# Eight heads weighed at a time and merged key and value tiles in a local-attention stack on eight cores

**Trace summary.** The page is one execution under the profiler, slowest core; times in us unless marked ns, Lnnn a source line. Parts: engine busy times, 40 slices in busy tenths (PEclk is TensorE's granted clock), DMA queues, the critical chain, the costliest instruction groups (busy, mean ns, idle before and its releaser), DMA issues. The chain is left out here.

```text
span 569.3 us, 10741 instructions; the slowest of 8 cores (563.6 to 569.3 us)
## 1 busy us (share of the span) xinstructions
PE 474.8 (83%) x3512; PEld 375.1 (66%) x3512; DVE 355.0 (62%) x1123; ACT 366.4 (64%) x985; POOL 314.9 (55%) x353
## 2 busy tenths in 40 slices
PE   1786666989899898989989898999989885678757
PEld 1654554777687777768777776777777764556546
DVE  3476556568766586666866687666875642367523
ACT  3476127678696777858796877959787671258411
POOL 1187067477747767477866777374865721127500
PEclk9878768899999899999999999999999997889769
DMA  7600073003342033602434033511334000310000
GB/s 222 219 2 1 1 248 129 13 6 112 116 159 88 0 113 117 241 6 51 123 110 187 6 112 117 203 43 38 117 94 184 7 1 6 129 73 2 1 1 20
DMA packets 13759, 48.65 MB, mean 85 GB/s; under 512 B 1940, under 2 KB 5384, under 8 KB 12168
## 3 DMA queue, kind: packets, MB, share of 16 engines
q1 hardware_dynamic: 13704, 47.96, 25.0%
HBM read 46.91 MB, written 0.26 MB: 83 GB/s over the span
## 5 line engine op out<-in xcount | busy, mean ns | idle before, releaser
L629 ACT ACTIVATE probs<-probs,nbias,qsc 128x128 f32<-128x128 f32 x192 | 92.6, 485 | 19.7 <-DVE nbias L463 19.4
L719 POOL TENSOR_TENSOR probs<-probs,rinv 128x512 f32<-128x512 f32 x48 | 58.6, 1221 | 79.1 <-DVE rinv L469 79.1
L704 POOL TENSOR_TENSOR qk_tok<-qk_tok,rot_tmp 128x512 f32<-128x512 f32 x48 | 65.3, 1361 | 30.5 <-DVE rot_tmp L425 30.5
L714 POOL TENSOR_TENSOR rn<-ssc,minus_half 128x8 f32<-128x8 f32 x48 | 79.6, 1658 | 4.0
L262 PE MATMUL ps_mm<-wh,xth 128*128 128x512 f32 x144 | 64.9, 451 | 9.1 <-DVE wl L531 7.9
L363 PE MATMUL ps_mm<-xnT,w 128*128 128x128 f32 (+1 forms) x528 | 65.4, 286 | 4.2 <-DVE xnT L500 4.2
L363 PEld LDWEIGHTS ps_mm<-xnT,w 128*128 128x128 f32 (+1 forms) x528 | 63.4, 199 | 6.6 <-issue 6.6
L417 DVE TENSOR_TENSOR qk_tok<-ps_mm,rope 128x512 f32<-128x512 f32 x48 | 33.1, 690 | 40.7 <-issue 30.0
L263 PE MATMUL ps_mm<-wl,xth 128*128 128x512 f32 x144 | 58.5, 406 | 0.0
L264 PE MATMUL ps_mm<-wh,xtl 128*128 128x512 f32 x144 | 57.9, 402 | 0.0
L457 DVE CUSTOM_DVE_ANT_0 probs<-ps_sim,mask 128x128 f32<-128x128 f32 x192 | 44.3, 286 | 19.0 <-PE ps_sim L278 14.4
(11 more groups left out here) (230 smaller groups left out, 1118.2 us busy)
## 6 DMA issues: line engine op xcount, KB each, us to landing
raw<-in_stack_w SPq DMA_DIRECT2D x30, 512.0 KB, 4.5
w<-in_stack_w SPq DMA_DIRECT2D x6, 1408.0 KB, 7.6
wo<-in_stack_w SPq DMA_DIRECT2D x6, 1024.0 KB, 5.0
w<-in_stack_w SPq DMA_DIRECT2D x6, 768.0 KB, 6.8
first_raw<-in_stack_w SPq DMA_DIRECT2D x6, 512.0 KB, 13.6
ffn_ints<-in_ffn_w SPq DMA_DIRECT2D x3, 768.0 KB, 7.4
raw<-in_c_w SPq DMA_DIRECT2D x3, 512.0 KB, 5.8
a_raw_w<-in_a_w SPq DMA_DIRECT2D x1, 768.0 KB, 9.0
```

The lines of the kernel that those rows point to most:

```text
L629: mm = sc.activation(probs[:, qd, c, :], probs[:, qd, c, :], ACT.Exp, bias=nbias[:, qd, c:c + 1], scale=qsc[:, s % 2, 4 * qd + c:4 * qd + ...
L704: gp.tensor_tensor(qk_tok[:, idx, :], qk_tok[:, idx, :], rot_tmp[:, i % 2, :], ALU.add).then_inc(qk_rotated, 1)
L714: gp.tensor_tensor(rn[:, s % 2, which, heads], ssc[:, s % 2, which, heads], minus_half[:], ALU.pow).then_inc(rn_ready[which], 1)
L719: gp.tensor_tensor(probs[:, qd], probs[:, qd], rinv[:, qd, :].unsqueeze(2).broadcast_to([P, 4, P]), ALU.mult).then_inc(normed, 1)
```

**Timings so far.**

| | us |
|---|---|
| median of 2 timed runs | 569.63 (568.04 to 571.22) |
| the profiled execution, its own time | 571.12 |
| its span on the slowest core (core 5) | 569.3 |
| spans of all cores | 563.6 to 569.3 |
| TensorE busy (matmuls) | 474.8 (83%) |
| ScalarE busy | 366.4 (64%) |
| VectorE busy | 355.0 (62%) |
| GpSimd busy | 314.9 (55%) |

**Computes.**

```python
for i in range(DEPTH):                       # DEPTH 6
    x = attn_layer(shift_tokens(x), Wqkv[i], q_scale[i], k_scale[i], Wo[i]) + x
    x = ffn_layer(shift_tokens(x), ln_g[i], ln_b[i], W1[i], b1[i], W2[i], b2[i]) + x

def attn_layer(x, Wqkv, qs, ksc, Wo):        # 16 heads of 64
    q, k, v = heads of (x @ Wqkv)
    q, k = l2norm(q) * qs, l2norm(k) * ksc
    q = q * cos * scale + rotate_half(q) * sin * scale
    k = k * cos / scale + rotate_half(k) * sin / scale
    # each window of 64 queries sees its own keys and those of the window before it
    sim = einsum('bhwie,bhwje->bhwij', q_windows, keys_of_two_windows) * 8.0
    attn = softmax(where(mask, -max, sim))
    out = einsum('bhwij,bhwje->bhwie', attn, values_of_two_windows)
    return out @ Wo
```

**Modification.** In the stack alone:

- Values are weighed and outputs projected for eight heads at a time: two groups in a half-step instead of four. ps_o is then filled whole, and the copy to oT is 128x512 instead of 128x256. Turning, scores, masks, exponentials and normalising stay in quads.
- Keys stand in one tile kT and values in v alone; kT0, kT1 and v_mixed become these two. The first tile of a layer writes its keys and values once; the second writes half of its values a second time, over the first half of the first tile's values.
- The factor 8 of the scores is no longer multiplied onto the inverse norms by VectorE (scale_queries); ScalarE squares the queries after a factor of 1/8, so the inverse norm comes out 8 times as large.
- The lists of jobs of all five engines are in another order.

```diff
 
 
 
-PE_ORDER = chain("""qk.0.1 qk.1.1 weigh.1.2 turn.2.2 qk.2.1 wo.0.2 weigh.2.2 turn.3.2 tr.0.1 wo.1.2 weigh.3.2 wo.2.2 wo.3.2
-    qk.3.1 tr.1.1 v.0.1 scores.0.1 tr.2.1 v.1.1 xnt.0.2 scores.1.1 hidden.0.2 hidden.1.2 hidden.2.2 tr.3.1
-    w2.0.2 turn.0.1 scores.2.1 xt.0.0 turn.1.1 weigh.0.1 scores.3.1""")
-DVE_ORDER = chain("""invert.2.2 low.3.1 qk.0.1 invert.3.2 qk.1.1 low.4.1 qk.2.1 wo.0.2 norm_keys.0.1 qk.3.1 row_stats.0.2
-    low.5.1 scale_queries.0.1 mask.0.1 norm_rows.0.2 xnt.0.2 mask.1.1 up.0.2 invert.0.1 norm_keys.1.1
-    up.1.2 low.1.0 low.0.-1 scale_queries.1.1 invert.1.1 w2.0.2 mask.2.1 xt.0.0 low.2.0 mask.3.1""")
-ACT_ORDER = chain("""move.0.2 xt.0.1 exp.2.2 move.1.2 qk.0.1 outputs.0.2 exp.3.2 qk.1.1 move.2.2 high.4.1 outputs.1.2 move.3.2
-    outputs.2.2 qk.2.1 outputs.3.2 high.5.1 tr.0.1 qk.3.1 high.2.0 tr.1.1 v.0.1 high.0.-1 tr.2.1 exp.0.1
-    v.1.1 gelu.0.2 high.1.-1 high.3.0 gelu.1.2 exp.1.1 tr.3.1""")
-POOL_ORDER = chain("""rope.0.-1 normalise.1.2 normalise.2.2 rotate.0.1 normalise.3.2 rotate.1.1 normk.0.1 normq.0.1 rotate.2.1
-    rotate.3.1 deviation.0.2 add_b2.0.2 normk.1.1 normq.1.1 normalise.0.1""")
-SP_ORDER = chain("""raw.0.-2 load_w1.0.1 raw.1.-2 load_w2.0.1 raw.2.-1 raw.3.-1 shift.0.1 load_wo.0.0 raw.4.-1 raw.5.-1""")
+PE_ORDER = chain("""xt.0.1 turn.0.2 scores.3.2 turn.1.2 qk.0.1 qk.1.1 weigh.0.2 turn.2.2 qk.2.1 turn.3.2 wo.0.2 weigh.1.2
+    tr.0.1 wo.1.2 qk.3.1 tr.1.1 v.0.1 scores.0.1 tr.2.1 v.1.1 xnt.0.2 scores.1.1 hidden.0.2 hidden.1.2
+    hidden.2.2 tr.3.1 w2.0.2 scores.2.1""")
+DVE_ORDER = chain("""low.0.0 low.3.1 invert.2.2 qk.0.1 invert.3.2 qk.1.1 low.4.1 low.5.1 qk.2.1 norm_keys.0.1 wo.0.2 low.1.0
+    qk.3.1 row_stats.0.2 mask.0.1 norm_rows.0.2 xnt.0.2 mask.1.1 invert.0.1 norm_keys.1.1 up.0.2 up.1.2
+    low.2.0 invert.1.1 w2.0.2 mask.2.1 xt.0.0 mask.3.1""")
+ACT_ORDER = chain("""exp.2.2 move.1.2 qk.0.1 exp.3.2 qk.1.1 move.2.2 outputs.0.2 high.2.0 qk.2.1 high.4.1 move.3.2 high.5.1
+    outputs.1.2 tr.0.1 qk.3.1 high.0.-1 tr.1.1 v.0.1 tr.2.1 exp.0.1 v.1.1 gelu.0.2 gelu.1.2 exp.1.1 tr.3.1
+    high.1.-1 high.3.0 xt.0.0 move.0.1""")
+POOL_ORDER = chain("""normalise.2.2 normalise.3.2 rotate.0.1 rotate.1.1 normk.0.1 normq.0.1 rotate.2.1 rotate.3.1 deviation.0.2
+    add_b2.0.2 normk.1.1 rope.0.-2 normalise.0.1 normq.1.1 normalise.1.1""")
+SP_ORDER = chain("""raw.4.0 raw.5.0 raw.0.-2 raw.1.-2 load_w2.0.1 raw.3.-1 raw.2.-2 load_w1.0.1 load_wo.0.0 shift.0.1""")
 BANK_USES = ("xt", "qk", "v", "tr", "xnt", "hidden", "w2")
 MM_BANKS = 3
 
...
     ssc = sb("ssc", [P, 2, 2, HEADS])
     rn = sb("rn", [P, 2, 2, HEADS])
     minus_half = sb("minus_half", [P, HEADS // 2])
-    qsc = sb("qsc", [P, 2, HEADS])
     qT = sb("qT", [P, TILES, PAIRS, P])
-    kT0 = sb("kT0", [P, PAIRS, P])
-
-    kT1 = sb("kT1", [P, PAIRS, 3, HALF])
+    kT = sb("kT", [P, PAIRS, 3, HALF])
     v = sb("v", [P, TILES, INNER])
-
-    v_mixed = sb("v_mixed", [P, INNER])
     probs = sb("probs", [P, QUADS, 4, P])
     probsT = sb("probsT", [P, 2, 4, P])
     mx = sb("mx", [P, QUADS, 4])
...
                     rows = slice(h * DH, (h + 1) * DH)
                     out = ps_sim[h][:, j, :]
                     if tile(s) == 0:
-                        mm = pe.matmul(out, qT[rows, 0, p, :], kT0[rows, p, :], start=True, stop=True)
+                        mm = pe.matmul(out, qT[rows, 0, p, :], kT[rows, p, 0:2, :], start=True, stop=True)
                         if j == 1:
                             mm.then_inc(sim_done, 1)
                         continue
                     for e in range(2):
-                        keys = kT1[rows, p, 0:2, :] if e == 0 else kT1[rows, p, 0:3:2, :]
+                        keys = kT[rows, p, 0:2, :] if e == 0 else kT[rows, p, 0:3:2, :]
                         mm = pe.matmul(out[e * HALF:(e + 1) * HALF, :], qT[rows, 1, p, e * HALF:(e + 1) * HALF], keys,
                                        start=True, stop=True)
                         if j == 1:
...
                 mm = pe.transpose(ps_pt[:, c * P:(c + 1) * P], probs[:, qd, c, :], ident[:])
             mm.then_inc(pt_done, 1)
 
-        def weigh_values(s, qd):
-            g = QUADS * s + qd
-            pe.wait_ge(pt_moved, g + 1)
-            pe.wait_ge(v_moved, 2 * s + (1 if qd < 2 else 2))
+        def weigh_values(s, c):
+            g = 2 * s + c
+            pe.wait_ge(v_moved, g + 1)
             if g:
                 pe.wait_ge(o_moved, g)
-            for j in range(2):
+            pe.wait_ge(pt_moved, QUADS * s + 2 * c + 2)
+            for j in range(4):
                 for h in range(2):
-                    head = 4 * qd + 2 * j + h
+                    head = 8 * c + 2 * j + h
                     cols = slice(head * DH, (head + 1) * DH)
                     out = ps_o[h * DH:(h + 1) * DH, j, :]
-                    turned = probsT[:, g % 2, 2 * j + h, :]
+                    turned = probsT[:, j // 2, 2 * (j % 2) + h, :]
                     if tile(s) == 0:
                         mm = pe.matmul(out, v[:, 0, cols], turned, start=True, stop=True)
                     else:
-                        pe.matmul(out[:, 0:HALF], v_mixed[:, cols], turned[:, 0:HALF], start=True, stop=True)
+                        pe.matmul(out[:, 0:HALF], v[:, 0, cols], turned[:, 0:HALF], start=True, stop=True)
                         mm = pe.matmul(out[:, HALF:P], v[:, 1, cols], turned[:, HALF:P], start=True, stop=True)
-                    if j == 1:
+                    if j == 3:
                         mm.then_inc(pv_done, 1)
 
-        def project_outputs(s, qd):
-            pe.wait_ge(o_moved, QUADS * s + qd + 1)
-            if qd == 0:
+        def project_outputs(s, c):
+            if c == 0:
                 pe.wait_ge(wo_in, 16 * (layer(s) + 1))
                 if s:
                     pe.wait_ge(y_added, s)
-            for j in range(2):
-                p = 2 * qd + j
+            pe.wait_ge(o_moved, 2 * s + c + 1)
+            for j in range(4):
+                p = 4 * c + j
                 mm = pe.matmul(ps_wo[:, 0:DIM], oT[:, s % 2, p, :], wo[:, p, :], start=p == 0, stop=p == PAIRS - 1)
-            if qd == QUADS - 1:
+            if c == 1:
                 mm.then_inc(wo_done, 1)
 
         def dense(use, idx, s):
...
             ve.tensor_tensor(keys, keys, rn[:, s % 2, 1, 8 * c:8 * c + 8].unsqueeze(2).broadcast_to([P, 8, DH]),
                              ALU.mult).then_inc(kn_ready, 1)
 
-        def scale_queries(s, c):
-            dve.wait_ge(rn_ready[0], 2 * s + c + 1)
-            if s >= 2:
-                dve.wait_ge(exp_done, QUADS * (s - 2) + 2 * c + 2)
-            ve.tensor_scalar(qsc[:, s % 2, 8 * c:8 * c + 8], rn[:, s % 2, 0, 8 * c:8 * c + 8], QKS, None,
-                             ALU.mult).then_inc(qsc_ready, 1)
-
         def mask_and_max(s, qd):
             g = QUADS * s + qd
             dve.wait_ge(sim_done, sims(s, qd))
...
                                                  op1=ALU.max, accum_out=mx[:, qd, c:c + 1])
             mm.then_inc(sim_masked, 1)
             dve.wait_ge(sim_masked, g + 1)
-            dve.wait_ge(qsc_ready, 2 * s + (1 if qd < 2 else 2))
+            dve.wait_ge(rn_ready[0], 2 * s + (1 if qd < 2 else 2))
             ve.scalar_tensor_tensor(out=nbias[:, qd, :], in0=mx[:, qd, :], scalar=-1.0,
-                                    in1=qsc[:, s % 2, 4 * qd:4 * qd + 4], op0=ALU.mult,
+                                    in1=rn[:, s % 2, 0, 4 * qd:4 * qd + 4], op0=ALU.mult,
                                     op1=ALU.mult).then_inc(bias_ready, 1)
 
         def invert_sums(s, qd):
...
             act.wait_ge(qk_done, i + 1)
             if i >= 2:
                 act.wait_ge(squares_summed, i - 1)
-            sc.activation(squares[:, i % 2, :], bank("qk", idx, s)[:], ACT.Square).then_inc(sq_ready, 1)
+            sc.activation(squares[:, i % 2, :], bank("qk", idx, s)[:], ACT.Square,
+                          scale=1.0 if idx % 2 else 1.0 / QKS).then_inc(sq_ready, 1)
 
         def move_values(s, c):
             out = bank("v", c, s)
             cols = slice(c * 512, (c + 1) * 512)
-            shared = slice(HALF, P) if tile(s) == 0 else slice(0, HALF)
             act.wait_ge(v_done, 2 * s + c + 1)
             if s:
-                act.wait_ge(pv_done, 2 * (QUADS * (s - 1) + 2 * c + 2))
+                act.wait_ge(pv_done, 2 * (2 * (s - 1) + c + 1))
             else:
-                act.wait_ge(zeroed, 5)
-            sc.copy(v_mixed[shared, cols], out[shared, :])
+                act.wait_ge(zeroed, 4)
+            if tile(s) == 1:
+                sc.copy(v[0:HALF, 0, cols], out[0:HALF, :])
             sc.copy(v[:, tile(s), cols], out[:]).then_inc(v_moved, 1)
 
         def move_heads_turned(s, idx):
...
                 act.wait_ge(sim_done, sims(s - 1, 2 * c + 1))
             if which == 0:
                 mm = sc.copy(qT[:, tile(s), pairs, :], out[:].rearrange("p (a q) -> p a q", a=4))
-            elif tile(s) == 0:
```

(30 more changed lines are left out.)

**Forecast.** TensorE was taken to bound the six-layer stack, where the whole change lies. From 569.6 us, 7 us saved in its waits and 3 us lost to coarser groups gave 565.6 us, with a range of 556 to 575.

**After the run.** Slower: a run takes 2.2% more time than it did.

The changed kernel takes 582.11 us (median of 11 runs, 578.41 to 587.83) where the kernel before takes 568.7 in the runs beside it: a ratio of 1.0218, with a 95% interval of 1.0192 to 1.0243. It is slower by 2.2%, where 565.6 us (556 to 575) had been forecast; whether the loss is over 2% lies inside the interval. Some executions of a kernel are slower by some per cent than the rest: the ratios leave these out, the medians don't.

A forecast was written before the change was run, and what follows sets the result against it.

The forecast's parts named there:

- I estimate that shorter ScalarE queues and the new order save 7 us: In the six-layer stack, shorter ScalarE queues and reordered job lists shorten TensorE's waits by 7 us, a third of its idle.
- TensorE's full clock of the profile before (0.99): In the stack between 100 and 460 us, TensorE runs at a granted clock of 0.99, its 2.4 GHz level.
- TensorE bounds the stack, its busy time stays, and at most its idle time can be won.: In the six-layer stack TensorE is busy 336.26 of 360 us, no matmul goes; at most 23.7 us idle can be won.
- ScalarE loses about 14 us, off the path.: In the stack, fewer copies on ScalarE: 6.3 us mixed values, 4.0 us outputs, 3.6 us keys, none on the bounding path.
- The new order saves 7 us and weighing eight heads at a time costs 3.: In the stack, TensorE's shortened waits save 7 us; coarser groups waiting for later, longer copies cost 3 us over twelve half-steps.
- the 4 us net: For the whole kernel, 7 us saved and 3 us lost, taking 569.6 us to 565.6 us.
- the guess: The estimated 7 us saving in TensorE's waits, among them 7.9 us for low parts of weights and 3.5 us for moved outputs.
- The 3 us for coarser groups: In twelve half-steps, second weighing waits for the fourth turned quad's copy, second projection for a 0.2 us longer copy: 3 us lost.
- The way to the other side that the prediction named: In twelve half-steps a longer chain exposes a 1.04 us ScalarE weight cast: 582 us without savings; 0.06 chance of over 2% slower.

**Why the prediction was wrong.**

It was wrong in its sign. The change is slower, 582.1 us where 568.7 was measured beside it and 565.6 forecast, and the main cause is one step that the prediction didn't take: it read the new lists of jobs as a saving and never asked what the new order of SyncE's list puts ahead of what. SyncE issues the transfers of the DMA queue. There, the 1 MB load of the output weights has moved ahead of the small transfer of shifted rows, in the same DMA queue. With these two jobs alone exchanged back the changed kernel took 561.1 us instead of 582.1 (ratio to before 0.9834 instead of 1.0218); with them alone exchanged in the kernel before, that took 582.8 instead of 570.5.

- *The step that failed: "I estimate that shorter ScalarE queues and the new order save 7 us".* The order of SyncE's list alone costs 1.0218 / 0.9834, 3.9% or about 21 us. The chain is: projection ends, the 1 MB load is issued, the rows of y are issued 1 us behind it and land after 5.6 and 6.0 us (2.3 and 3.1 us at the same place with the rows sent first), the statistics wait, the normalised rows come late, and TensorE idles 3.4 to 4.3 us for them in five of the twelve half-steps (six layers of two tiles). With the rows sent first it idles 0.3 to 0.8 us in four of the five and 2.2 us in one. The Trainium skill (DMA: Bandwidth & Descriptors, Queues, rings and completion order) says that SyncE's transfers share one ring on each of the DMA engines and that each engine takes descriptors in ring order. By that rule a small transfer gets its turn behind the bytes ahead of it, and the runs agree: with half of the load ahead of the rows the kernel took 570.4 us, and 0.41 of the loss was left. They don't rule out that the transfers share bandwidth instead.
- *Not in the sum: the clock.* The prediction took TensorE's full clock of the profile before (0.99) as given. In the 6 us behind each of the five long idle times the granted clock was 0.50 to 0.72. Over four layers in a row with the same 1,921 matmuls, the changed kernel's TensorE was busy for 247.5 us and, with the rows sent first, for 242.2; its idle time was 25.8 and 15.3 us. So the slower clock made 5.3 us of the loss there and the idle time 10.5. The Trainium skill (TensorE: Matmul & The Clock Gate, HAM oscillation) describes this: a wait for a DMA lets the clock fall, and the work after it starts slowly. The trace agrees: behind an idle time of 3.69 us eight score matmuls took 1.23 us instead of 0.71.
- *TensorE bounds the stack, its busy time stays, and at most its idle time can be won.* That TensorE bounds it held, and this has a reverse side that the prediction left out: an engine that is busy for 93% of the time has little room for a new wait. What delays the one serial chain (projection, addition, shift, statistics, normalising) beyond the matmuls that cover it, about 6 us of them here, showed up as idle time of TensorE. That its busy time stays held only roughly: in layers at a granted clock of 1.00 the same 481 matmuls take 60.8 us before and 59.7 us with the change and the rows sent first, about half of what such a layer gains. Why is not known.
- *ScalarE loses about 14 us, off the path.* The right copies went; what that brought by itself, no run shows. ScalarE's busy time fell by 9.2 us, from 366.4 to 357.2. The durations add up to more, since copies in a row overlap in the records: one of 0.58 us that starts at 183.24 us is followed by the next at 183.72.
- *The new order saves 7 us and weighing eight heads at a time costs 3.* Without the exchange in SyncE's list, the rest of the change makes the kernel 1.7% faster, 561.1 against 570.5 us, so the 4 us net were too few. TensorE's wait for the low parts of the weights, 7.9 us in all, is gone; VectorE's list now has the split ahead of the statistics that wait for the shifted rows. This was one of the waits that the guess counted on. The 3 us for coarser groups are wrong in sign, or the groups cost nothing: weighing four heads at a time again, in the kernel with the shifted rows first, took 565.3 us and not 558. What the merged tiles, the dropped scaling and the orders of the other engines bring one by one was not run.
- *The way to the other side that the prediction named, 582 us by a weight cast on ScalarE ahead of a copy in twelve half-steps.* Its number agrees with the measurement by luck. That order of ScalarE's list is still there in the kernel that takes 561.1 us, so it isn't the cause.

**What to carry to other kernels.**

When the jobs of a DMA queue are reordered, look for a small transfer on the critical path that now follows a large one set free by the same event, and price it with the landing time of the large one: 1 MB ahead made a transfer of 2 to 3 us one of 5 to 6 us. The remedy is free here: send the small one first, since nobody needs the weights for another half-step. Read every engine's list in a reordering, the queue's too. Where the bounding engine is at 93%, a new wait can cost more than itself, for the clock that falls behind it: here a microsecond of it cost 1.4 us on average over four layers.

**What the runs showed of the hardware.**

- Rows of 56 and 7.5 KB issued 1 us behind a 1 MB load landed after 5.6 and 6.0 us, the load itself after 7.3. In the same kernel with the rows issued ahead of it they took 2.3 and 3.1 us, and the load 5.0: counted from the addition of the attention output, the load lands after 6.8 us in the one and 6.9 in the other, so it lost nothing by being second.
- An idle time of TensorE of 3.69 us was followed by a granted clock of 0.50 and 0.61 in the stretches from 222 to 228 us. With the rows sent first, layers whose longest wait for xn is 0.74 us keep a clock of 1.00 throughout, but at 246 us it fell to 0.50, where the longest idle time just before was 1.18 us: a short wait isn't always free of this.
- One late DMA can reach TensorE by whatever stands behind its wait in VectorE's list. In the kernel before with the load sent first, TensorE's added wait was not the normalised rows but for the low parts of the weights: 16.3 us in five places, instead of 7.9.
